# Attention inputs: projections on fp32r halves, rests kept in PSUM, and another DRAM order for the parts of queries and keys

### Which function is being tuned?

```python
x = x + 0.5 * _L0_ffn_ref(_layernorm(x), ...)
x = x + _L0_attn_ref(_layernorm(x), Wq, Wk, Wv, Wo)      # this stage
x = x + 0.5 * _L0_ffn_ref(_layernorm(x), ...)
...                                                       # gelu experts, scan, gelu experts

def _L0_attn_ref(x, Wq, Wk, Wv, Wo):                      # HEADS = 16, Dh = 16
    q = (x @ Wq).reshape(B, T, H, Dh)
    k = (x @ Wk).reshape(B, T, H, Dh)
    v = (x @ Wv).reshape(B, T, H, Dh)
    scores = jnp.einsum('bthd,bshd->bhts', q, k)
    scores = scores * jnp.tril(jnp.ones((T, T)))
    attn = jax.nn.softmax(scores / T ** 0.5, axis=-1)
    return jnp.einsum('bhts,bshd->bthd', attn, v).reshape(B, T, H * Dh) @ Wo
```

### Which lines change?

The weights and the transposed chunk are kept as two fp32r halves: the high one rounded by ScalarE, the low one a difference taken by GpSimd (weights) or VectorE (chunk). Each product is three matmuls on halves in place of one on fp32. GpSimd normalises the chunk in two passes of 128 x 1024, two chunks ahead of the products in VectorE's order. The rests overwrite the product in PSUM, ScalarE rounds part two, and VectorE writes part three as a difference. The parts have two buffers. In DRAM a chunk's tokens are the innermost dimension.

```diff
-        xnT = sb("xnT", [P, 2, KD, CH])
+        weight_hi = {n: sb(n + "_hi", list(w[n].shape), R32) for n in w}
+        weight_lo = {n: sb(n + "_lo", list(w[n].shape), R32) for n in w}
+        xnT_hi = sb("xnT_hi", [P, 2, KD, CH], R32)
+        xnT_lo = sb("xnT_lo", [P, 2, KD, CH], R32)
-        rest = sb("rest", [P, 2, 2, CH])
-        parts = sb("parts", [P, TQ, 3, CH], BF16)
+        parts = sb("parts", [P, 2, TQ, 3, CH], BF16)
...
 # vector
-            def split(c, m):
-                dve.tensor_tensor(rest[:, m % 2, 0, :], qk[:, m, :], parts[:, m, 0, :], ALU.subtract).then_inc(chain, 1)
-                dve.tensor_copy(parts[:, m, 1, :], rest[:, m % 2, 0, :]).then_inc(chain, 1)
-                dve.tensor_tensor(rest[:, m % 2, 1, :], rest[:, m % 2, 0, :], parts[:, m, 1, :], ALU.subtract).then_inc(chain, 1)
-                dve.tensor_copy(parts[:, m, 2, :], rest[:, m % 2, 1, :]).then_inc(s_parts, 1)
+            def low_half(c, par, k):
+                dve.wait_ge(s_hi, c * KD + k + 1)
+                dve.tensor_tensor(xnT_lo[:, par, k, :], half[:, k, :], xnT_hi[:, par, k, :], ALU.subtract).then_inc(s_lo, 1)
+            def rest_of(c, par, m):
+                dve.wait_ge(s_p1, c * TQ + m + 1)
+                dve.tensor_tensor(qk[:, m, :], qk[:, m, :], parts[:, par, m, 0, :], ALU.subtract).then_inc(s_rest, 1)
+            def part3(c, par, m):
+                dve.wait_ge(s_p2, c * TQ + m + 1)
+                dve.tensor_tensor(parts[:, par, m, 2, :], qk[:, m, :], parts[:, par, m, 1, :], ALU.subtract).then_inc(s_parts, 1)
+            def chunk(c, par, norm_ahead=True, last=False):
+                rest_of(c, par, 0)
+                rest_of(c, par, 1)
+                part3(c, par, 0)
+                if not last:
+                    for k in range(KD):
+                        low_half(c + 1, 1 - par, k)
+                part3(c, par, 1)
+                rest_of(c, par, 2)
+                if norm_ahead:
+                    norm(c + 2)
+                part3(c, par, 2)
+                rest_of(c, par, 3)
+                part3(c, par, 3)
...
 # gpsimd
+            def norm_apply(c):
+                inverse(c)
+                pool.wait_ge(s_T, c * KD)
+                pool.tensor_tensor(xn[:, :, :], x[:, tiles(c, 0, CT), :], wide(mean_var[:, :, 0]), ALU.subtract).then_inc(s_centred, 1)
+                pool.wait_ge(s_rstd, c + 1)
+                pool.wait_ge(s_centred, c)
+                pool.tensor_tensor(xn[:, :, :], xn[:, :, :], wide(rstd[:, :]), ALU.mult).then_inc(s_xn, 1)
+            inverse(0)
+            pool.memset(v_pad[:, :, :, :, :], 1.0).then_inc(s_pads, 1)
+            for n, name in enumerate(("wq", "wk", "wv")):
+                if name == "wv":
+                    norm_apply(1)
+                pool.wait_ge(s_whi, n + 1)
+                pool.tensor_tensor(weight_lo[name][:, :, :], weight[name][:, :, :], weight_hi[name][:, :, :], ALU.subtract).then_inc(s_wlo, 1)
+            with pool.Fori(2, CHUNKS) as c:
+                norm_apply(c)
...
 # scalar
+            def chunk(c, par, first=False, last=False):
+                part1(c, par, 0)
+                part1(c, par, 1)
+                part2(c, par, 0)
+                if not last:
+                    for k in range(KD):
+                        high_half(c + 1, 1 - par, k)
+                part2(c, par, 1)
+                part1(c, par, 2)
+                part2(c, par, 2)
+                part1(c, par, 3)
+                part2(c, par, 3)
+                if first:
+                    act.wait_ge(s_pads, 1)
+                keep_v(c, par, 0)
+                keep_v(c, par, 1)
...
 # tensor
                 for k in range(KD):
-                    last = pe.matmul(qk[:, m, :], wide[:, k, (m % 2) * P:(m % 2 + 1) * P], xnT[:, par, k, :],
-                                     start=(k == 0), stop=(k == KD - 1))
+                    pe.matmul(qk[:, m, :], weight_lo[name][:, k, cols], xnT_hi[:, par, k, :], start=(k == 0), stop=False)
+                    pe.matmul(qk[:, m, :], weight_hi[name][:, k, cols], xnT_hi[:, par, k, :], start=False, stop=False)
+                for k in range(KD):
+                    last = pe.matmul(qk[:, m, :], weight_hi[name][:, k, cols], xnT_lo[:, par, k, :], start=False, stop=(k == KD - 1))
...
+            def chunk(c, par, first=False, last=False):
+                pe.wait_ge(s_lo, c * KD + KD)
                 for m in range(TQ):
-                    project(c, par, m)
+                    project(c, par, m, first)
+                    if m == 1 and not last:
+                        turn_halves(c + 1)
                 project_v(c, par, 0)
-                if not last:
-                    turn_halves(c + 1)
                 project_v(c, par, 1)
...
 # sync
-                        sp.dma_start(qk_parts[m // 2, heads, part * DH:(part + 1) * DH, here], parts[:, m, part, :]).then_inc(s_st[m], 16)
+                        sp.dma_start(qk_parts[m // 2, here, heads, r * DH:(r + 1) * DH, :].rearrange("c h d t -> (c h) d t"),
+                                     parts[:, par, m, r, :]).then_inc(s_st[par][m], 16)
...
 # attention, load
-                                     qk_parts[which, bass.ds(g * GH, GH), part * DH:(part + n) * DH, bass.ds(b * T + half * HALF, HALF)]
-                                     .rearrange("h r t -> r h t")).then_inc(s_ld[2 * par + half], 16)
+                                     here[:, part * DH:(part + n) * DH, :].rearrange("h r t -> r h t")).then_inc(s_ld[2 * par + half], 16)
...
 # build
-        qk_parts = nc.dram_tensor("qk_parts", (2, HEADS, PARTS * DH, TOKENS), BF16, kind="Internal").ap()
+        qk_parts = nc.dram_tensor("qk_parts", (2, CHUNKS, HEADS, PARTS * DH, CH), BF16, kind="Internal").ap()
```

More of the change, by code:

```diff
@@ L1159, in attention_inputs @@
         v_ps = psum("v", [P, 2, 2, D])
-        s_w = sem("weights_here")
+        s_w = {n: sem(f"{n}_here") for n in w}
         s_stat = sem("stats_ready")
@@ L1167, in attention_inputs @@
         s_T = sem("half_transposed")
-        s_Tc = sem("half_kept")
+        s_hi = sem("high_half_kept")
+        s_lo = sem("low_half_kept")
+        s_whi = sem("weights_high_half_ready")
+        s_wlo = sem("weights_low_half_ready")
+        s_centred = sem("centred")
         s_qk = sem("qk_ready")
@@ L1171, in attention_inputs @@
         s_p1 = sem("part1_ready")
-        chain = sem("dve_steps")
+        s_rest = sem("rest_ready")
+        s_p2 = sem("part2_ready")
         s_parts = sem("parts_ready")
@@ L1175, in attention_inputs @@
         s_pads = sem("v_pad_set")
-        s_st = [sem(f"parts_stored_{m}") for m in range(TQ)]
+        s_st = [[sem(f"parts_stored_{m}_{par}") for m in range(TQ)] for par in ("even", "odd")]
         s_vst = [sem("v_stored_even"), sem("v_stored_odd")]
@@ L1189, in norm @@
                 last.then_inc(s_stat, 1)
+                if not (isinstance(c, int) and c == 0):
+                    dve.wait_ge(s_xn, c)
                 dve.wait_ge(s_stat, c + 1)
@@ L1196, in norm @@
                 dve.tensor_scalar(var_eps[:, :], mean_var[:, :, 1], EPS, None, ALU.add).then_inc(s_var, 1)
[L1197 to L1202, removed]
@@ L1203, in norm @@
-                last.then_inc(s_xn, 1)
-            def split(c, m):
-                base = c * TQ * 3 + 3 * m
-                dve.wait_ge(s_p1, c * TQ + m + 1)
-                dve.tensor_tensor(rest[:, m % 2, 0, :], qk[:, m, :], parts[:, m, 0, :], ALU.subtract).then_inc(chain, 1)
-                dve.wait_ge(chain, base + 1)
-                dve.tensor_copy(parts[:, m, 1, :], rest[:, m % 2, 0, :]).then_inc(chain, 1)
-                dve.wait_ge(chain, base + 2)
-                dve.tensor_tensor(rest[:, m % 2, 1, :], rest[:, m % 2, 0, :], parts[:, m, 1, :], ALU.subtract).then_inc(chain, 1)
-                dve.wait_ge(chain, base + 3)
-                dve.tensor_copy(parts[:, m, 2, :], rest[:, m % 2, 1, :]).then_inc(s_parts, 1)
@@ L1216, in chunk @@
-            def chunk(c, par, last=False):
-                split(c, 0)
-                if not last:
-                    norm(c + 1)
-                for m in range(1, TQ):
-                    split(c, m)
-            norm(0)
+            def low_half(c, par, k):
+                dve.wait_ge(s_hi, c * KD + k + 1)
+                if not (isinstance(c, int) and c <= 1):
+                    dve.wait_ge(s_v, 2 * (c - 1))
+                dve.tensor_tensor(xnT_lo[:, par, k, :], half[:, k, :], xnT_hi[:, par, k, :], ALU.subtract).then_inc(s_lo, 1)
@@ L1224, in _ @@
+            norm(0)
+            dve.wait_ge(s_rstd, 1)
+            for t in range(CT):
+                last = dve.tensor_scalar(xn[:, t, :], x[:, t, :], mean_var[:, t, 0:1], rstd[:, t:t + 1], ALU.subtract, ALU.mult)
+            last.then_inc(s_xn, 1)
+            norm(1)
+            for k in range(KD):
+                low_half(0, 0, k)
             chunk(0, 0)
-            with dve.Fori(0, CHUNKS // 2 - 1) as pair:
```

(90 more changed lines are left out.)

### What did one profiled run look like?

How to read it: one execution, slowest core, us unless ns; L and a number is a source line. 1 busy time by engine, 2 the same in 40 slices (tenths; PEclk the granted TensorE clock), 3 DMA queues, 4 the chain that set the end, 5 groups by cost and what they waited for, 6 DMA issues and landing times. The chain is left out here.

```text
span 2907.1 us, 42998 instructions
## 1 busy us (share of the span) xinstructions
PE 2585.4 (89%) x12792; PEld 1660.6 (57%) x12792; DVE 2054.0 (71%) x4098; ACT 1415.8 (49%) x2628; POOL 771.5 (27%) x734
## 2 busy tenths in 40 slices
PE   6999988599999999599998799996878788699997
PEld 5888865244444444388887677773323233277775
DVE  4666658677777775256665578876899999768775
ACT  3333223166666666223332466754455555357664
POOL 1011000023333333210100122204676767612120
PEclk9999989599999999699999799997898988889999
DMA  5212125413222231121121011101112212011012
GB/s 159 66 44 73 59 67 184 122 50 75 72 68 72 74 74 46 37 97 66 44 73 37 30 59 59 58 30 61 59 59 77 63 62 68 24 59 59 30 58 87
DMA packets 146941, 193.33 MB, mean 67 GB/s; under 512 B 22849, under 2 KB 85249, under 8 KB 146561
## 3 DMA queue, kind: packets, MB, share of 16 engines
q1 hardware_dynamic: 146816, 191.84, 21.9%
HBM read 164.88 MB, written 26.51 MB: 66 GB/s over the span
## 5 line engine op out<-in xcount | busy, mean ns | idle before, releaser
L1676 DVE TENSOR_REDUCE a_max_of<-a_a 128x1 f32<-128x512 f32 (+3 forms) x608 | 382.7, 659 | 137.6 <-PE a_a L1756 81.0
L1604 ACT ACTIVATE a_probs<-a_b 128x512 f32<-128x512 f32 (+3 forms) x768 | 334.8, 498 | 146.0 <-PE a_b L1768 114.1
L2117 POOL TENSOR_TENSOR a_hc<-a_h,a_c_ring 128x512 f32<-128x512 f32 x256 | 324.7, 1275 | 83.6 <-DVE a_h L2043 72.0
L759 DVE SCALAR_TENSOR_TENSOR a_hid<-a_u,a_gelu_b,a_gate_bc 128x512 f32<-128x512 f32 x320 | 236.7, 743 | 124.4 <-ACT a_u L934 97.1
L374 ACT ACTIVATE a_silu<-a_x 128x512 f32<-128x512 f32 x160 | 95.6, 597 | 461.0 <-PE a_x L464 461.0
L2278 PE MATMUL a_y<-a_hc,w_ident 128*128 128x512 f32 x512 | 308.9, 704 | 6.5 <-POOL a_hc L2117 5.8
L2182 ACT ACTIVATE a_decay<-a_delta,a_a_neg 128x512 f32<-128x512 f32 x256 | 182.7, 720 | 220.8 <-DVE a_h L2043 213.6
L233 DVE TENSOR_TENSOR a_prod<-a_silu,a_x 128x512 f32<-128x512 f32 x160 | 109.9, 687 | 235.8 <-PE a_x L470 234.4
L1752 PE MATMUL a_a<-a_k_stack,a_q_stack 96*128 96x512 bf16 (+3 forms) x768 | 237.0, 347 | 39.2 <-DVE a_k_stack L1723 24.4
L934 ACT ACTIVATE a_u<-a_u,w_f_b 128x512 f32<-128x512 f32 x336 | 220.2, 656 | 104.6 <-PE a_u L1034 103.2
L1768 PE MATMUL a_b<-a_q_stack,a_k_stack 99*128 99x512 bf16 (+3 forms) x768 | 199.7, 335 | 12.0 <-ACT a_probs L1604 7.3
(11 more groups left out here) (245 smaller groups left out, 6088.9 us busy)
## 6 DMA issues: line engine op xcount, KB each, us to landing
a_gate_bc<-gate_rows SPq DMA_DIRECT2D x288, 256.0 KB, 4.6
a_c_ring<-c_rows SPq DMA_DIRECT2D x128, 256.0 KB, 3.2
qk_parts<-a1i_parts SPq DMA_DIRECT2D x96, 128.0 KB
v_rows<-a1i_v_pad SPq DMA_DIRECT2D x8, 1024.0 KB, 5.8
a_v_group<-v_rows SPq DMA_DIRECT2D x16, 512.0 KB, 4.5
a_inv_wide<-den_rows SPq DMA_DIRECT2D x64, 128.0 KB, 2.7
a_q_stack<-qk_parts SPq DMA_DIRECT2D x32, 192.0 KB, 3.0
a_k_stack<-qk_parts SPq DMA_DIRECT2D x96, 64.0 KB, 3.0
```

What stands on the lines that cost most here:

```text
L759: dve.scalar_tensor_tensor(out=out, in0=act_out, scalar=gelu_b1[:, u:u + 1], in1=gate_bc[:, e, :], op0=ALU.subtract, op1=ALU.mult).then_in ...
L1604: act.activation(probs[:, j % 2, h, lo:hi], b_ps[:, n % 3, lo % HALF:(hi - 1) % HALF + 1], ACT.Exp, scale=float(T) ** -0.5).then_inc(s_exp, 1)
L1676: dve.tensor_reduce(max_of[:, lo // HALF, heads[0]:heads[-1] + 1, i], a_ps[:, n % 2, 0:len(heads) * (hi - lo)].rearrange("p (h k) -> p h k ...
L2117: pool.tensor_tensor(hc[:, s % 4, :], h[:, s % 4, :], c_ring[:, i % RING, :], ALU.mult).then_inc(s_hc, 1)
```

### What were the times without the change?

| what | value |
|---|---|
| time, median of three runs | 2900.98 us (2897.55 to 2903.59) |
| profiled execution, its own time | 2908.95 us |
| span of that execution | 2907.1 us |
| busy over the span | PE 89%, DVE 71%, ACT 49%, POOL 27% |
| DMA queue q1 | 21.9% of 16 engines |
| stage `attention_inputs` in the span | about 400 to 524 us |

### Faster or slower?

Change in run time: -0.3%.

The changed kernel takes 2890.9 us, the median of 20 runs, against 2900.66 us before (20 runs): ratio 0.997, 95% interval 0.996 to 0.9979, 9.8 us faster. Single executions of the changed kernel lie between 2885.52 and 2905.5 us, so small differences of the total say little. The sharper measure here is the stretch from the first statistics of the stage to the first load of the next stage, read from one trace each: 131.75 us before, 120.78 us after, 10.97 us less. That is about the whole gain. (The two profiled spans differ by 20.6 us; the rest lies in other stages. In the attention stage that execution of the kernel before had a granted clock of 0.90 to 0.98 between 580 and 780 us, which is a mean of its two levels, 1.2 and 2.4 GHz, over stretches of 40 us; the one after had 1.00, the upper level, from 607 us to about 1120 us.)

A forecast was written before the change was run, and what follows sets the result against it. It took GpSimd to bind in a 12.7 us loop; seven chunks saving about 1 us each, some 2 us at the first and about 1 us at the last made 10 us off 2900.98: 2891 us, range 2879 to 2903.

The forecast's parts named there:

- The sign: Whole kernel: faster by over 0.2% with chance 0.66, within 0.2% 0.21, slower 0.13.
- the origin: Attention-input stage, old chunk: TensorE, busy 13.10 of 14.00 us, and the order in which it meets VectorE set the chunk.
- the sum: Attention-input stage: seven chunks save about 1 us each, first some 2 us, last about 1 us; 10 us of 2900.98.
- TensorE stops binding: TensorE in each chunk: 48 split matmuls replace the fp32 ones and take 7.7 us, beside unchanged transposes.
- VectorE's 9.5 us: VectorE in each chunk: ten passes at 0.69 us and the statistics make about 9.5 us.
- The buffers end the wait for stores: ScalarE in each chunk: its 1.71 us wait for a store goes, as the parts have two buffers.
- GpSimd now binds: GpSimd in each chunk: it becomes the limit, with two passes over 1024 elements about 5.1 us, after the 1.01 us power.
- a loop of 12.7 us: One chunk's loop: statistics to power 2.2 us, power 1.0, GpSimd passes 5.3, transposes 0.7, halves 2.1, products 1.4.
- The forecast's rival: GpSimd needs 3.8 us for each pass; loop 15.3 us, time about 2911 us; slower overall had chance 0.13.
- Moving the same bytes: Stores to DRAM: the new order moves the same bytes; the DMA queues were put at 0.57 in one old chunk.
- The new DRAM order gives nothing: DRAM layout of the parts: the new order was given no gain in time.
- The start: Start of the attention-input stage: the first normalised chunk comes some 2 us earlier.

### Why the prediction came out at the measured time, and where its steps missed

It forecast 2891 us, and 2890.9 us was measured. The sign and the origin were right: TensorE and VectorE held the old chunk, and shortening their work gave the gain. One chunk's arithmetic went from 13.74 to 11.16 us, and SyncE, which before waited 17.2 us for parts behind the start of the stage, then waited 1.7 us. But three steps missed, and that the sum met the time is luck: over seven chunks the loop was 11 us shorter than summed, and the stores, which the sum did not have, and a later start took about as much away. "The stage" here is the stretch from its first statistics to the next stage's first load, 131.75 us before and 120.78 us after the change.

- **TensorE stops binding**: right. Four products and the values take 8.3 us of TensorE's time in one chunk of the trace (four of 1.37 us and 2.87 us) where 7.7 us was summed, and TensorE now waits for the normalised chunk. VectorE's 9.5 us adds up to 8.9 us from the durations (ten passes of 0.69 us, and 1.40, 0.38 and 0.17 us for the statistics); nothing hung on it.
- **The buffers end the wait for stores**: the wait did end, but it was worth little. The old kernel with two buffers of parts alone took 2898.16 us against 2898.29, with the stage 1.3 us shorter.
- **"GpSimd now binds", in a loop of 12.7 us**: wrong twice. The term that was mis-sized is its pass over 1024 elements: 1.90 us, not the 2.55 us taken from twice a pass over 512 in another stage. Nearer rows stood in the trace of the kernel before (groups of instructions: busy us, mean ns):

```profile
L1565 POOL TENSOR_TENSOR a_out_sum<-a_masked_out,a_out_raw 128x1024 f32<-128x1024 f32 x16 | 37.5, 2346 | 33.3 <-ACT a_out_raw L1647 33.3
L881 POOL TENSOR_TENSOR a_xn<-a_xn,a_rstd 128x1024 f32<-128x1024 f32 x16 | 33.5, 2091 | 2.3
L878 POOL TENSOR_TENSOR a_xn<-x,a_mean_var 128x1024 f32<-128x1024 f32 x16 | 31.6, 1976 | 0.0
```

  The first reads two full operands of 1024 elements, 2.35 us. The other two are the same two passes in another stage, with one value for 256 elements as second operand: 2.09 and 1.98 us, with which the loop comes to about 11.7 us by an estimate. The forecast's rival, 3.8 us for such a pass, is in no row either. The loop was 11.16 us, and seven chunks would have saved 18 us instead of 7. And the loop does not end the stage: with GpSimd's second pass left out it fell to 9.82 us and the stage by only 1.1 us.
- **What ends the stage, which the sum did not have**: the stores. Moving the same bytes, they were taken as done beside the arithmetic, from a DMA share of 0.57. That mean hides that a store of parts runs at half: 0.54 and 188 GB/s while parts alone flow. Once the arithmetic needs 11.16 us a chunk, the stores at 12.13 us are the longer, and the stage ends about 20 us after VectorE's last part (498.3 us to 518.4 us; 12.8 us before the change). With the parts kept so that a store's outermost size is 128 rows instead of 8 heads, the share while parts alone are stored rose to 0.80 and the stage fell from 120.78 to 107.54 us. This is the main cause of a stage 11 us shorter and not 18.
- **The new DRAM order gives nothing**: right. With the old order put back into the changed kernel the stage took 119.83 us against 120.78.
- **The start**: wrong. The first normalised chunk was to come some 2 us earlier; it came 2.7 us later in the stage (8.7 us after its start instead of 6.0), and the first store, which counts, 3.8 us later. VectorE's first normalising passes took 5.48 us instead of 1.38, with GpSimd's memset and a difference of the weights beside them. Only the second normalised chunk came 2.0 us earlier (18.1 us instead of 20.1).

The Trainium skill, page "DMA: Bandwidth & Descriptors", section "Why a DMA increments its semaphore by 16 and not by 1", says that a copy runs on the largest number of engines up to 16 that divides the slowest dimension larger than one of both sides; by that rule a store of 8 heads uses 8 engines and one of 128 rows all 16. The trace agrees as far as it goes: 8 or 9 packets in flight with 8 heads, 15 (median) with 128 rows; on which engines they ran it does not show. It also fits that moving the values to another issuer did not help (stage 122.79 us), if their bytes go through the same engines.

Still open: which part of the arithmetic, the fp32r products, the normalising on GpSimd or the rests in PSUM, was needed most, and whether it would have given the gain without the second buffer. None was run alone; that the arithmetic gave the gain rests on the traces and on what the buffers and the DRAM order did not give.

### What carries over to other kernels?

When the engines of a stage get faster, ask at once what the stores need for the same chunk, at the rate that they show alone, not at their share of a window in which they wait. Look at the outermost size of both sides of a transfer: 8 held the DMA share to a half, 128 did not. And follow a stage's gain to the next stage, because a DRAM order that suits the stores can cost the loads.

### What did the runs show of the hardware that was not expected?

VectorE's four normalising passes took four times as long beside GpSimd's work. Timeline before, where the memset was over by then but an instruction of 4 elements ran into it:

```profile
399.44 3.51 POOL L1233 MEMSET a1i_v_pad<- 128x4096 f32 x1 [61.74 <-POOLq L78]
...
401.45 1.53 DVE L1196 TENSOR_SCALAR a1i_var_eps<-a1i_mean_var 128x4 f32<-128x4 f32 x1
...
404.10 1.38 DVE L1201 TENSOR_SCALAR a1i_xn<-x,a1i_mean_var,a1i_rstd 128x256 f32<-128x256 f32 x4 [1.12 <-POOL a1i_rstd L1236]
```

and after:

```profile
399.58 0.17 DVE L1205 TENSOR_SCALAR a1i_var_eps<-a1i_mean_var 128x4 f32<-128x4 f32 x1
...
400.79 3.51 POOL L1269 MEMSET a1i_v_pad<- 128x4096 f32 x1
400.87 5.48 DVE L1239 TENSOR_SCALAR a1i_xn<-x,a1i_mean_var,a1i_rstd 128x256 f32<-128x256 f32 x4 [1.12 <-POOL a1i_rstd L1257]
404.26 1.30 POOL L1274 TENSOR_TENSOR a1i_wq_lo<-a1i_wq,a1i_wq_hi 128x512 fp32r<-128x512 f32 x1
```

Taken one by one, the first pass took 3.57 us and ended 0.14 us after the memset; the second took 1.34 us and ended 0.15 us after GpSimd's difference of the weights; the last two took 0.40 us each, as all four did before (0.41). In the kernel before, the instruction of 4 elements took 1.53 us instead of 0.17 and ended with the memset, as if one engine had stood still for the other; the statistics, begun 0.04 us after the memset there, kept their 1.40 us. The Trainium skill, page "SBUF — State Buffer", section "SBUF: two separate sides", says that GpSimd and VectorE's two-port modes take one shared pair of ports in turn, and that the later one waits for the whole instruction. These rows agree, though they do not show in which mode an instruction ran; no run moved the memset alone.
